# Gated cross attention and quantised feed-forward: two pairs of score banks, P V in the shared ring, a written-out opening and closing

### What is the reference?

```python
def layernorm(t, g, b, eps): return (t - mean(t)) * rsqrt(var(t) + eps) * g + b
# cross attention: queries from x, keys and values from [ctx, x]
xn = layernorm(ctx, gm, bm, 1e-5); ln = layernorm(norm(x), gl, bl, 1e-5)
q = ln @ Wq                                   # 512 -> 8 heads of 64
k, v = split(concat([xn, ln], tokens) @ Wkv)  # 512 tokens
attn = softmax((q * 8) @ k.T)                 # 256 x 512 for each head
x1 = x + tanh(g_xattn) * ((attn @ v) @ Wout)
# feed-forward on int8-like values with ternary weights
h = quant(norm(x1)) @ ternary(w1).T           # 512 -> 2048
h = silu(depthwise_conv3(h) + conv_b)
out = x1 + tanh(g_ffn) * (quant(h) @ ternary(w2).T)
```

### Which lines change?

The ring of shared banks goes from five to four, and the P V results take their place in it; the bank of `pv_ps` and the fifth one become a second pair of score banks (`SIMS = 2`). So the scores of unit s + 1 can be written while unit s is still read. The users of the ring now stand in one global list, which also has the transposes of the feed-forward weights and the two means. Every engine gets a written-out opening (to iteration 4), a new steady step (iterations 5 to 31) and a written-out closing. The six small vectors and two gates are loaded as contiguous rows, turned by TensorE and copied by VectorE, instead of by scattered element loads. The wait on stored results is kept for each half apart.

```diff
-GEN = 5
-SIMS = 1
-LAST = B + 5
+GEN = 4
+SIMS = 2
+STEADY = 5
-        pv_ps = pb("pv_ps", [P, 512])
         def bank_free(b, use, part):
-            return slot_free(b + USES[POS[use, part]][2], POS[use, part])
+            n = NTH[b, use, part] - GEN
+            while n >= 0 and ORDER[n][1] == "pad":
                 n -= GEN
+            if n < 0:
+                return None
+            b, use, part = ORDER[n]
+            reader, per_batch, count = READERS[use, part]
+            return reader, per_batch * b + count
...
             def constants():
-                    for i, vec in enumerate((gm, bm, gl, bl)):
-                        sp.dma_start(affine[:, i, :], vec.rearrange("(c p) -> p c", p=P)).then_inc(sig.consts_loaded, 16)
+                for i, vec in enumerate((gm, bm, gl, bl)):
+                    sp.dma_start(crows[0:DT, i * P:(i + 1) * P], vec.rearrange("(c p) -> c p", p=P)).then_inc(sig.consts_loaded, 16)
...
             def pv(b, pair, k):
-                if due(PAIRS * b + pair):
-                    pe.wait_ge(sig.oT_lo, PAIRS * b + pair)
+                if free := bank_free(b, "pv", pair):
+                    pe.wait_ge(*free)
+                ps = bank(b, "pv", pair)[:, 0:S]
...
# SyncE
+            def opening():
+                load_ctx(0); constants(); load_x(0); load_projection(0); load_projection(1); load_projection(2); load_ctx(1)
...
# TensorE
+            def step(t, par):
+                k(t - 2, 3); f1(t - 4, 4); f1(t - 4, 5); f2(t - 5, 0, 0); f2(t - 5, 0, 1); pv(t - 3, 3, 1 - par)
+                f2(t - 5, 0, 2); f2(t - 5, 0, 3); sim(t - 2, 4); sim(t - 2, 5); xT(t - 1, 0); f1(t - 4, 6); f1(t - 4, 7)
+                wo(t - 3, 0); f2(t - 5, 1, 0); f2(t - 5, 1, 1); f2(t - 5, 1, 2); f2(t - 5, 1, 3); xT(t - 1, 1); wo(t - 3, 1)
+                v(t - 1, 0); pv(t - 2, 0, par); v(t - 1, 1); q(t - 1, 0); sim(t - 2, 6); sim(t - 2, 7); amax(t - 4)
+                k(t - 1, 0); second_scales(t - 4); q(t - 1, 1); pv(t - 2, 1, par); v(t - 1, 2); first_units(t - 3)
+                sim(t - 1, 0); sim(t - 1, 1); k(t - 1, 1); f1(t - 3, 0); f1(t - 3, 1); v(t - 1, 3); k(t - 1, 2); ctxT(t, 0)
+                pv(t - 2, 2, par); ctxT(t, 1); f1(t - 3, 2); f1(t - 3, 3); sim(t - 1, 2); sim(t - 1, 3)
...
             pe.wait_ge(sig.const_ready, 1)
-            iterations(pe, iteration)
+            opening()
+            for t in range(STEADY, B):
+                step(t, t % 2)
+            closing()
...
# ScalarE
-                if at(t, 0):
-                    load_w2()
-                if at(t, 0):
-                    projection_hi(0)
-                if at(t, 0):
-                    load_w1b()
-                if at(t, 0):
-                    projection_hi(1)
...
+            def opening():
+                ctx_norm(0); kv_affine(0, 0); kv_affine(0, 1); kv_hi(0, 0); kv_hi(0, 1); projection_hi(0); x_norm(0)
+                load_w1b(); projection_hi(1); kv_affine(0, 2); kv_affine(0, 3); kv_hi(0, 2); kv_hi(0, 3); projection_hi(2)
+                load_w2(); v_hi_(0, 0, 0); v_hi_(0, 1, 0); load_w1a(); ctx_norm(1); k_hi_(0, 0); magnitudes(0); q_hi_(0, 0)
```

More of the change, by code:

```diff
@@ L284, in build @@
[L284 to L292, removed]
-        def bank_free(b, use, part):
-            return slot_free(b + USES[POS[use, part]][2], POS[use, part])
[L298 to L307, removed]
-                n -= GEN
@@ L310, in iterations @@
-        def iterations(eng, iteration):
-            for t in range(LAST):
-                iteration(t, t % 2)
+        READERS = {
+            ("k", 3): (sig.k_lo, DT, 4), ("f1", 4): (sig.conv_ready, CT, 10), ("f1", 5): (sig.u_ready, FCH, 6),
+            ("f2", 0): (sig.out_ready, TT, 1), ("pv", 3): (sig.oT_lo, PAIRS, 4), ("xT", 0): (sig.zT_ready, 8, 6),
+            ("f1", 6): (sig.conv_ready, CT, 14), ("f1", 7): (sig.u_ready, FCH, 8), ("wo", 0): (sig.x1_ready, TT, 1),
+            ("f2", 1): (sig.out_ready, TT, 2), ("xT", 1): (sig.zT_ready, 8, 8), ("wo", 1): (sig.x1_ready, TT, 2),
+            ("v", 0): (sig.v_lo, KT, 1), ("pv", 0): (sig.oT_lo, PAIRS, 1), ("v", 1): (sig.v_lo, KT, 2),
+            ("q", 0): (sig.q_lo, 2, 1), ("amax", 0): (sig.am2_ready, 1, 1), ("k", 0): (sig.k_lo, DT, 1),
+            ("s2", 0): (sig.sc2_ready, 1, 1), ("q", 1): (sig.q_lo, 2, 2), ("pv", 1): (sig.oT_lo, PAIRS, 2),
+            ("v", 2): (sig.v_lo, KT, 3), ("d1", 0): (sig.dq1_ready, 1, 1), ("k", 1): (sig.k_lo, DT, 2),
+            ("f1", 0): (sig.conv_ready, CT, 2), ("f1", 1): (sig.u_ready, FCH, 2), ("v", 3): (sig.v_lo, KT, 4),
+            ("k", 2): (sig.k_lo, DT, 3), ("ctxT", 0): (sig.zT_ready, 8, 2), ("pv", 2): (sig.oT_lo, PAIRS, 3),
+            ("ctxT", 1): (sig.zT_ready, 8, 4), ("f1", 2): (sig.conv_ready, CT, 6), ("f1", 3): (sig.u_ready, FCH, 4),
+            ("wT", 0): (sig.wT_ready, 0, 1), ("wT", 1): (sig.wT_ready, 0, 2), ("wT", 2): (sig.wT_ready, 0, 3),
+            ("wT", 3): (sig.wT_ready, 0, 4), ("wT", 4): (sig.wT_ready, 0, 5), ("wT", 5): (sig.wT_ready, 0, 6),
+            ("wT", 6): (sig.wT_ready, 0, 7), ("wT", 7): (sig.wT_ready, 0, 8), ("wT", 8): (sig.wT_ready, 0, 9),
+            ("wT", 9): (sig.wT_ready, 0, 10), ("wT", 10): (sig.wT_ready, 0, 11), ("wT", 11): (sig.wT_ready, 0, 12),
+            ("wT", 12): (sig.wT_ready, 0, 13), ("wT", 13): (sig.wT_ready, 0, 14), ("wT", 14): (sig.wT_ready, 0, 15),
+            ("wT", 15): (sig.wT_ready, 0, 16), ("wT", 16): (sig.wT_ready, 0, 17), ("wT", 17): (sig.wT_ready, 0, 18),
+            ("wT", 18): (sig.wT_ready, 0, 19), ("wT", 19): (sig.wT_ready, 0, 20), ("wT", 20): (sig.wT_ready, 0, 21),
+            ("wT", 21): (sig.wT_ready, 0, 22), ("wT", 22): (sig.wT_ready, 0, 23), ("wT", 23): (sig.wT_ready, 0, 24),
+            ("wT", 24): (sig.wT_ready, 0, 25), ("wT", 25): (sig.wT_ready, 0, 26), ("wT", 26): (sig.wT_ready, 0, 27),
+            ("wT", 27): (sig.wT_ready, 0, 28), ("wT", 28): (sig.wT_ready, 0, 29), ("wT", 29): (sig.wT_ready, 0, 30),
+            ("wT", 30): (sig.wT_ready, 0, 31), ("wT", 31): (sig.wT_ready, 0, 32), ("mean", 0): (sig.wmean_ready, 0, 1),
+            ("mean", 1): (sig.wmean_ready, 0, 2),
+        }
@@ new lines, in build, with bank @@
+        OPENING_USES = [
[17 rows of a table added]
+            (4, "ctxT", 1),
+        ]
+        STEADY_USES = [
[4 rows of a table added]
+            (0, "ctxT", 0), (2, "pv", 2), (0, "ctxT", 1), (3, "f1", 2), (3, "f1", 3), (0, "pad", 0), (0, "pad", 1),
+            (0, "pad", 2),
+        ]
+        CLOSING_USES = [
[11 rows of a table added]
+        ]
+        ORDER = OPENING_USES + [(t - lag, use, part) for t in range(STEADY, B) for lag, use, part in STEADY_USES] + CLOSING_USES
+        NTH = {use: n for n, use in enumerate(ORDER) if use[1] != "pad"}
+        def bank(b, use, part):
+            return gen[:, NTH[b, use, part] % GEN, :]
@@ L345, in constants @@
             def constants():
[L347 to L353 removed]
+                for i, vec in enumerate((gm, bm, gl, bl)):
+                    sp.dma_start(crows[0:DT, i * P:(i + 1) * P], vec.rearrange("(c p) -> c p", p=P)).then_inc(sig.consts_loaded, 16)
+                sp.dma_start(crows[0:CT, 4 * P:5 * P], conv_b.rearrange("(c p) -> c p", p=P)).then_inc(sig.consts_loaded, 16)
+                sp.dma_start(crows[0:CT, 5 * P:8 * P], conv_w.rearrange("(c p) a k -> c (p a k)", p=P)).then_inc(sig.consts_loaded, 16)
+                for i, g in enumerate((g_xattn, g_ffn)):
+                    sp.dma_start(crows[0:1, 8 * P + i:8 * P + i + 1], g.rearrange("(o n) -> o n", o=1)).then_inc(sig.consts_loaded, 16)
             def load_projection(i):
@@ L411, in store @@
             def store(b, j, k):
-                if j == 0 and due(b):
-                    sp.wait_ge(sig.out_stored, 16 * TT * b)
+                if due(b):
+                    sp.wait_ge(sig.out_stored[j], 16 * b)
                     sp.sem_inc(sig.passed, 1)
@@ new lines, in closing @@
+            def closing():
+                load_residual(29); transpose_hi(30, 0); transpose_lo(30, 0); transpose_hi(30, 1); transpose_lo(30, 1)
+                store(27, 0, 1); store(27, 1, 1); transpose_hi(30, 2); transpose_lo(30, 2); transpose_hi(30, 3)
+                transpose_lo(30, 3); transpose_hi(30, 4); transpose_lo(30, 4); load_residual(30); transpose_hi(30, 5)
+                quant_transpose(29); transpose_lo(30, 5); transpose_hi(30, 6); transpose_lo(30, 6); transpose_hi(30, 7)
+                transpose_lo(30, 7); transpose_hi(31, 0); transpose_lo(31, 0); transpose_hi(31, 1); store(28, 0, 0)
+                transpose_lo(31, 1); transpose_hi(31, 2); transpose_lo(31, 2); transpose_hi(31, 3); store(28, 1, 0)
+                transpose_lo(31, 3); transpose_hi(31, 4); transpose_lo(31, 4); transpose_hi(31, 5); quant_transpose(30)
+                transpose_lo(31, 5); transpose_hi(31, 6); transpose_lo(31, 6); transpose_hi(31, 7); transpose_lo(31, 7)
+                load_residual(31); store(29, 0, 1); store(29, 1, 1); quant_transpose(31); store(30, 0, 0); store(30, 1, 0)
```

(107 more changed lines are left out.)

703 lines of the change are left out of this document (225 added, 478 removed), and 32 rows, old and new, of tables (CLOSING_USES, OPENING_USES, STEADY_USES).

### What did one profiled run look like?

How to read it: one execution, slowest core, us unless ns; L and a number is a source line. 1 busy time by engine, 2 the same in 40 slices (tenths; PEclk the granted TensorE clock), 3 DMA queues, 4 the chain that set the end, 5 groups by cost and what they waited for, 6 DMA issues and landing times. The chain is left out here.

```text
span 2109.7 us, 42478 instructions
## 1 busy us (share of the span) xinstructions
PE 1976.9 (94%) x13834; PEld 1116.6 (53%) x13896; DVE 1967.1 (93%) x3603; ACT 1757.1 (83%) x3498; POOL 972.2 (46%) x1000
## 2 busy tenths in 40 slices
PE   0989999999999999999999999999999999999865
PEld 0455555555555555555555555555555555555432
DVE  2598999999999999999999999999999999999987
ACT  2957998988998889889998988998889889998741
POOL 2322544455445445554544455445445554544343
PEclk9999999999999999999999999999999999999977
DMA  6336555565656455556455564655555556554530
GB/s 229 95 66 128 98 104 105 103 121 101 121 108 111 100 107 110 111 114 121 101 106 103 103 121 101 124 114 105 98 112 107 114 107 121 103 107 83 100 65 20
DMA packets 621752, 225.13 MB, mean 107 GB/s; under 512 B 584672, under 2 KB 584672, under 8 KB 621024
## 3 DMA queue, kind: packets, MB, share of 16 engines
q1 hardware_dynamic: 618928, 214.04, 52.1%
q10 hardware_dynamic: 2608, 8.39, 1.1%
HBM read 62.96 MB, written 16.78 MB: 38 GB/s over the span
## 5 line engine op out<-in xcount | busy, mean ns | idle before, releaser
L789 ACT ACTIVATE probs<-sim_ps,nmax 128x512 f32<-128x512 f32 x512 | 349.0, 691 | 150.3 <-DVE nmax L1110 115.4
L1463 POOL TENSOR_TENSOR p_split<-probs,p_split 128x1024 f16<-128x1024 f32 x96 | 212.8, 2217 | 357.7 <-ACT p_split L813 319.9
L1450 POOL TENSOR_TENSOR late<-late,sc 128x1024 f32<-128x1024 f32 x128 | 321.1, 2530 | 101.2 <-ACT sc L881 101.2
L1110 DVE TENSOR_REDUCE nmax<-sim_ps 128x2 f32<-128x1024 f32 x256 | 310.8, 1214 | 17.9 <-PE sim_ps L521 15.4
L635 PE MATMUL gen<-xqT,wT 128*128 128x256 bf16 x2048 | 264.7, 276 | 12.8 <-DVE late L1220 8.4
L1433 POOL TENSOR_SCALAR late<-late,cw,cb 128x256 f32<-128x256 f32 x256 | 155.1, 614 | 231.9 <-issue 216.7
L644 PE MATMUL gen<-wT,late 128*128 128x512 bf16 x962 | 243.0, 385 | 11.3 <-DVE late L1180 7.7
L635 PEld LDWEIGHTS gen<-xqT,wT 128*128 128x128 bf16 x2048 | 191.9, 99 | 94.9 <-issue 54.6
L1125 DVE SCALAR_TENSOR_TENSOR p_split<-probs,rinv,p_split 128x512 f16<-128x512 f32 x320 | 224.2, 740 | 5.4 <-ACT p_split L801 5.1
L801 ACT ACTIVATE p_split<-probs,rinv 128x512 f16<-128x512 f32 x320 | 212.2, 714 | 6.3 <-DVE rinv L1117 6.3
L472 PE MATMUL gen<-wkv_h,kvT_h 128*128 128x512 f16 x512 | 195.9, 383 | 2.3 <-DVE wT L1080 2.3
(11 more groups left out here) (135 smaller groups left out, 5057.2 us busy)
## 6 DMA issues: line engine op xcount, KB each, us to landing
cin<-in_ctx SPq DMA_DIRECT2D x32, 512.0 KB, 4.5
xin<-in_x SPq DMA_DIRECT2D x32, 512.0 KB, 4.3
late<-in_x SPq DMA_DIRECT2D x32, 512.0 KB, 4.4
out<-late SPq DMA_DIRECT2D x64, 256.0 KB, 2.1
pT<-p_split SPq DMA_TRANSPOSE x512, 3.3
late<-in_L_ffn_w ACTq DMA_DIRECT2D x1, 4096.0 KB, 18.0
wT<-in_L_xattn_Wkv SPq DMA_DIRECT2D x1, 2048.0 KB, 16.3
late<-in_L_ffn_w ACTq DMA_DIRECT2D x1, 2048.0 KB, 10.6
```

What stands on the lines that cost most here:

```text
L789: nc.scalar.activation(probs[:, s % 2, h, :], sim_ps[:, s % SIMS, h, :], ACT.Exp, bias=nmax[:, s % 2, h:h + 1], scale=1.0, accum_out=psums ...
L1110: nc.vector.tensor_reduce(nmax[:, s % 2, :], sim_ps[:, s % SIMS, :, :], AX.X, ALU.max, negate=True).then_inc(sig.max_ready, 1)
L1450: nc.gpsimd.tensor_tensor(silus(i), silus(i), rows(), ALU.mult) \
L1463: nc.gpsimd.tensor_tensor(p_split[:, s % 2, 1, :], probs[:, s % 2, :, :].rearrange("p h n -> p (h n)"), p_split[:, s % 2, 0, :], ALU.subtr ...
```

### How long did it take before?

| what | value |
|---|---|
| median of three runs | 2110.54 us |
| the profiled execution, its own time | 2111.52 us |
| its span in the trace | 2109.7 us |
| TensorE busy | 1976.9 us, 94% |
| VectorE busy | 1967.1 us, 93% |
| ScalarE busy | 1757.1 us, 83% |
| GpSimd busy | 972.2 us, 46% |
| mean granted TensorE clock | 0.982 |

### Faster or slower?

Change in run time: +5.6%.

The changed kernel takes 2227.8 us (2227.05 to 2228.92, 3 runs) against 2110.54 us. The ratio is 1.056, with an interval of 1.053 to 1.058: it is slower by 117 us.

What follows compares the result with a forecast made beforehand. The prediction took TensorE to bound the steady part, with VectorE close behind. From 2110.5 us it took 3 (steady part), 24 (opening) and 7 (closing), giving 2076 us, with a range of 2050 to 2108.

Steps and rivals of the forecast that it cites:

- The opening, 24 us less: Kernel start: first context and x loaded before weights, so projections begin near 27 us instead of 56; 24 of 29 us kept.
- The closing, 7 us less: Kernel end: interleaving three rows fills some of TensorE's idle time behind VectorE; 7 us less, as VectorE is itself busy.
- The steady part, 3 us less, plus or minus 12: 330 to 1920 us: second score banks gain, P V in a ring of four costs; 3 us less, plus or minus 12.
- At most the 9.7 us that TensorE stands idle in the steady part could be won: 330 to 1920 us: a second pair of score banks wins back at most TensorE's 9.7 us idle.
- The strongest way to the other side: Steady steps: ring of four makes TensorE and VectorE wait 1.6 us more in 27 steps, 43 us, 2123 us; slower 0.12.

### Why was the prediction wrong?

I predicted 2076 us, and the changed kernel took 2227.8. The main cause: in the new order of VectorE's list, its product of 128x2 values for d1 (the factor that undoes the first quantisation of the feed-forward) is issued while GpSimd multiplies the hidden row, and VectorE is held until that instruction ends, 2.2 us instead of 0.21. The delay brings the cast of `xq` (the quantised tokens) into the next GpSimd instruction (2.5 instead of 0.42 us) and a quantisation into the one after. With d1's product alone moved to ScalarE the kernel takes 2054.2 us; with an unused product of the same form put back at its place 2222.5 us; with an unused reciprocal there 2054.5 us.

- **The opening, 24 us less: right in mechanism, too small.** I had the projections begin at 27 us instead of 56, and took 24 us of the 29 as lasting. They begin at 21.6 us instead of 55.5 (Wkv's split starts at 13.5 us, not 17.1, as Wkv had landed sooner), and the first row reaches its channel maxima 37.2 us earlier. All the 34 us lasted, and 3 more.
- **The closing, 7 us less: did not come.** I had taken that interleaving three rows would fill idle time of TensorE at the end. After the last row's channel maxima 25.0 us remain in both kernels, and TensorE stands idle 54.7 us of the last 130 before (1980 to 2110 us) and 53.8 of the last 126 after. VectorE is the busy engine there, before and after. From the channel maxima of row 28 to those of row 31 it takes 142.1 us before, 146.3 after, and 149.2 with d1's product alone moved to ScalarE: the new closing costs about 7 us where I had it win 7.
- **The steady part, 3 us less, plus or minus 12: the step that failed.** It went from 60.8 to 66.5 us a step, 153 us more over the rows. I took the lengths of VectorE's instructions as fixed, since "the change leaves the matmuls and the vector work as they are". The runs showed that the length of a piece on VectorE depends on what GpSimd does beside it, and thus on the order: VectorE's busy time rose by 118 us with hardly any piece added. In the old list, the scale that GpSimd multiplies the hidden row by was made after the first scale and d1, so GpSimd could not start on the hidden row before d1 was made (1033.00 us for d1 and 1035.67 for GpSimd in one step). In the new list it is the other way round, and d1 comes 2.6 us after GpSimd's start (1003.35 and 1000.77).
- **What the hold costs.** The step with d1 on ScalarE is 59.7 us, 6.8 less than in the changed kernel. TensorE has about 4.0 us of idle time a step less (idle 95.4 us of 1500 with the hold, 6.4 without, at 22.5 and 25 steps), and the granted clock, 0.96 in the mean, goes to 1.00, which is 0.04 of 66.5, or 2.7 us. 4.0 + 2.7 = 6.7 us. The late cast delays the transposed `xq`, TensorE waits 2.1 us for it and 1.7 us for a bank whose reader is behind on VectorE, and then its clock is at half for 3.4 or 6.8 us, in turn from step to step; half of the mean of 5.1 us is 2.6 us, which agrees.
- **At most the 9.7 us that TensorE stands idle in the steady part could be won: too tight.** Without the hold a step is 1.05 us shorter than before, 28 us over 27 steps, though TensorE was idle only 0.4 us of a step. So a TensorE shown as busy held hidden pauses: the recorded lengths of neighbouring matmuls overlap (in the opening one of 0.63 us starts 0.43 us after the one before), and a pause shorter than the overlap does not show as idle. The starts of the matmuls in the traces show where it lay. Both kernels have 428 matmuls a step, and usually the next one starts at most 216 ns after one of 512 columns and 109 ns after a shorter one. Over 16 steady steps, it starts more than 60 ns later than that 25 times a step before, 2.90 us in all, and 18 times, 1.94 us, without the hold. Of the difference, 0.39 us is one wait for a bank; the other pauses, about 0.1 or 0.2 us each, stand almost all where TensorE passes from one kind of matmul to another (projection, scores, P V, feed-forward), which the new list does less often. No run changed that alone.
- **The strongest way to the other side** was named as TensorE and VectorE waiting for each other in a ring of four, 1.6 us more a step, 2123 us. The waits did come, at 3.8 us a step, but not by the ring: with the same ring and lists and two of GpSimd's four scalings a row cut short (the rest of these parts stays unscaled), next to none are left (1.6 us in 25 steps), and the kernel takes 2039.3 us. In the old order, though, a ring of four, with P V still outside it, costs about 452 us (2563.2 us), so the danger was real; it does not show in the new order.

Without the hold, my sum has its sign right: 2054.2 us against 2110.5, of which 37.2 us come before the first channel maxima, 18.6 between the first and the last, and 0.4 behind them. The 18.6 are 25.7 gained up to row 28 less 7.1 lost over the last three rows. That this time lies in my range is in part luck, as none of the three terms has the size that I gave it.

### What carries over to other kernels?

Before an order is changed, list the pairs of instructions that lengthen each other when they run side by side, here VectorE's casts and products with a scalar from SBUF to SBUF against GpSimd's products of two tensors, and treat a new order as a new set of such pairs. A tiny instruction can be the dearest: compare the mean length of every group, by shape, with its length elsewhere, and move the small one that is first in the row of delays to an engine or a form that isn't held. A busy share near 100% need not be work: at least 118 of VectorE's 2085 busy us were waiting that the profile counts as busy.

### What did the runs show of the hardware that was not expected?

- A VectorE product over 128x2 values took 2.2 us beside a GpSimd product over 128x1024 that had begun before it, and a reciprocal of the same 128x2 values at the same moment took 0.15 us. A small size was no protection here; the form was.
- A hold is contagious: one of 2.0 us made the cast 1.9 us longer and one of four quantisations 1.9 us (2507 against 650 ns; the mean of the four 1168 against 699), and the step 6.8 us. In the kernel before, the same kind of hold stood on the product that makes `un1` (1097 ns instead of 169), but it was not passed on: in one step the cast behind it ended at 1035.59, just ahead of the next GpSimd product (1035.67). No run took that hold away.
- After two waits of TensorE of 2.6 and 1.2 us, 1.05 us of work apart, the granted clock fell to 0.50 for 3.4 us, and for 6.8 us in the next step; in the kernel before, with waits of 0.4 us a step and one of 0.9 us, it stayed at 1.00 through the steady part. The Trainium skill, in its page "TensorE: Matmul & The Clock Gate", section "Part 1: The HAM clock gate", gives two states of this clock, 1.2 and 2.4 GHz. The trace agrees: windows of 0.5 us in that stretch read 0.50 or 1.00, and 0.54 and 0.55 only where the clock changed.
- A TensorE that is shown as busy all the time still paused, mostly by about 0.1 us, where it passed from one kind of matmul to another: 25 pauses a step before (one of them a wait for a bank) and 18 in the new order without the hold. The difference, 0.96 us, is nearly all of the 1.05 us that such a step is shorter.
